# Spline attention: four head pairs in one program, sums inverted per row block, output projection inside the pipeline

## The diff under test

The four pairs of both images run in one program of 196 blocks, after both projection stages. K and V have two buffers each and the next pair's are loaded during the current one; each block's 64 query columns come by DMA from DRAM instead of a GpSimd copy. ScalarE copies each block's result to `raw`, and its two groups of 32 sum rows onto the output rows of `sums`; VectorE takes the reciprocal of `sums` (128 x 64), GpSimd multiplies, TensorE projects with two matmuls into spare columns of the banks of `right_sides`, and VectorE adds 128 x 128 results to X. Finished parts of X are stored during the last pair. `finish_pair3` is gone.

```diff
-        attention3(nc, m)
-
-        stored = ctx.enter_context(nc.semaphore("stored"))
-        with nc.Block() as block:
-            @block.sync
-            def _(sp):
-                for u in range(UNITS):
-                    sp.dma_start(out[u // 2, (u % 2) * P:(u % 2 + 1) * P].rearrange("c h w -> c (h w)"), m.X[:, u, :]).then_inc(stored, 16)
-                sp.wait_ge(stored, 16 * UNITS)
+        attention3(nc, m, out)
...
+PAIRS3 = 2 * B
+BLOCKS3 = PAIRS3 * TILES3
...
+def pipeline_pairs(eng, stages):
...
+    lags = max(lag for _, lag in stages)
+
+    def edge(k):
+        for fn, lag in stages:
+            if 0 <= k - lag < BLOCKS3:
+                fn(eng, k - lag, (k - lag) % 2, (k - lag) // TILES3)
+    head = lags + lags % 2
+    turns = (TILES3 - head) // 2
+    for p in range(PAIRS3):
+        first = TILES3 * p
+        for k in range(first, first + head):
+            edge(k)
+        with eng.Fori(0, turns) as i:
+            for k in (first + head, first + head + 1):
+                for fn, lag in stages:
+                    fn(eng, 2 * i + (k - lag), (k - lag) % 2, p)
+        for k in range(first + head + 2 * turns, first + TILES3):
+            edge(k)
+    for k in range(BLOCKS3, BLOCKS3 + lags):
+        edge(k)
+
+
...
+def attention3(nc, m, out):
...
-        k.q_dram, k.k_dram = dram("q3_dram", (P, L)), dram("k3_dram", (P, L))
-        k.v_dram = dram("v3_dram", (TILE, TILES, HEADS3 * VW))
-        k.sum_dram, k.rinv_dram = dram("sum3_dram", (2, L)), dram("rinv3_dram", (2, L))
+        k.q_dram = [dram(f"q3_dram{b}", (P, L)) for b in range(B)]
+        k.k_dram = [dram(f"k3_dram{b}", (P, L)) for b in range(B)]
+        k.v_dram = [dram(f"v3_dram{b}", (TILE, TILES, HEADS3 * VW)) for b in range(B)]
             project3(nc, m, b, k)
-            for pair in range(2):
-                with ExitStack() as st:
-                    buf = lambda name, shape: st.enter_context(nc.sbuf_tensor(f"{name}_{b}{pair}", shape, F32))
-                    QO = buf("QO3", [P, L])
-                    kan_attention3(nc, m, b, pair, k, QO)
-                    finish_pair3(nc, m, b, pair, k, QO)
+        kan_attention3(nc, m, k, out)
...
+        K = [sb(f"K{r}", [P, 4, SUB]) for r in range(2)]
+        V = [sb(f"V{r}", [TILE, TILES, 2, VW]) for r in range(2)]
...
+        raw, sums = sb("raw", [P, QT3]), sb("sums", [P, QT3])
+        o = [sb(f"o{r}", [P, QT3]) for r in range(2)]
...
+        yp = up[:, :, SUB:SUB + QT3]
...
+                def load_pair(p):
+                    bb, pair = p // 2, p % 2
+                    rows = k3.k_dram[bb][VW * pair:VW * (pair + 1), :].rearrange("p (g j c) -> p g j c", g=4, j=2)
+                    for j in range(2):
+                        sp.dma_start(K[p % 2][VW * j:VW * (j + 1), :, :], rows[:, :, j, :]).then_inc(loaded, 16)
+                    sp.dma_start(V[p % 2][:, :, :, :].rearrange("p j h c -> p j (h c)"), k3.v_dram[bb][:, :, 2 * VW * pair:2 * VW * (pair + 1)]).then_inc(loaded, 16)
+
+                def store(bb, cols):
+                    for f in range(HALVES):
+                        sp.dma_start(out[bb, f * P:(f + 1) * P].rearrange("c h w -> c (h w)")[:, cols], m.X[:, HALVES * bb + f, cols]).then_inc(out_stored, 16)
+
+                stores = 0
+                for T in range(BLOCKS3):
+                    p, t = T // TILES3, T % TILES3
+                    bb, pair = p // 2, p % 2
+                    if T >= 2:
+                        sp.wait_ge(s_made, 4 * (T - 2) + 12)
+                    for j in range(2):
+                        sp.dma_start(q[T % 2][VW * j:VW * (j + 1), :], k3.q_dram[bb][VW * pair:VW * (pair + 1), QT3 * t:QT3 * (t + 1)]).then_inc(q_ready, 16)
+                    if T == 0:
+                        load_pair(0)
+                    sp.wait_ge(q_ready, 32 * (T + 1))
+                    if t == 6 and p + 1 < PAIRS3:
+                        sp.wait_ge(loaded, 48 * (p + 1))
+                        if p >= 1:
+                            sp.wait_ge(s_made, 4 * TILES3 * p + 8)
+                            sp.wait_ge(weighed, 7 * TILES3 * p + 2)
+                        load_pair(p + 1)
+                    if T == 2 * TILES3 + 8:
+                        sp.wait_ge(x_added, 2 * TILES3 + 4)
+                        store(0, slice(0, L))
+                        stores += HALVES
+                    if p == 3 and t % 7 == 6 and t > 6:
+                        c = t // 7 - 1
+                        sp.wait_ge(x_added, 3 * TILES3 + 7 * (c + 1) + 4)
+                        store(1, slice(CHUNK * c, CHUNK * (c + 1)))
+                        stores += HALVES
+                sp.wait_ge(x_added, BLOCKS3 + 4)
+                store(1, slice(CHUNK * (CHUNKS - 1), L))
+                stores += HALVES
+                sp.wait_ge(loaded, 48 * PAIRS3)
+                sp.wait_ge(out_stored, 16 * stores)
 
-                def stage_q(eng, t, r):
-                    eng.wait_ge(s_made, 4 * t + 4)
-                    eng.tensor_copy(q[r][:, :], QO[:, bass.ds(QT3 * t, QT3)]).then_inc(q_ready, 1)
+                def divide(eng, t, r, p):
+                    eng.wait_ge(inverted, t + 1)
+                    eng.wait_ge(y_made, t + 1)
+                    eng.tensor_tensor(o[r][:, :], raw[:, :], sums[:, :], ALU.mult).then_inc(divided, 1)
...
-                        order.append((stage_q, -1))
+                        order.append((divide, 3))
...
                 def scores(g):
-                    def stage(eng, t, r):
+                    def stage(eng, t, r, p):
                         if g == 0:
-                            eng.wait_ge(q_ready, t + 1)
...
                 def right_side(g):
-                    def stage(eng, t, r):
...
+                        if g == 0:
+                            eng.wait_ge(x_added, t + 1)
...
-                            eng.wait_ge(placed, t + 1)
+                            eng.wait_ge(placed, 3 * t + 3)
...
+                def project_out(eng, t, r, p):
+                    eng.wait_ge(divided, t + 2)
+                    eng.wait_ge(right_gated, 4 * t + 16 if not isinstance(t, int) else min(4 * t + 16, 4 * BLOCKS3 + 1))
+                    for f in range(HALVES):
+                        mm = eng.matmul(yp[:, f, :], k3.wo[:, p % 2, f, :], o[r][:, :], start=True, stop=True)
+                    mm.then_inc(y_made, 1)
...
+                                      (scores(1), 0), (project_out, 4), (right_side(3), 1), (turn(1), 2), (weigh(0), 2), (turn(2), 2),
...
+                def add_output(eng, t, r, p):
+                    eng.wait_ge(y_made, t + 3)
+                    X = m.X[:, HALVES * (p // 2):HALVES * (p // 2 + 1), bass.ds(QT3 * (t - TILES3 * p), QT3)]
+                    eng.tensor_tensor(X, X, yp, ALU.add).then_inc(x_added, 1)
+
+                def invert(eng, t, r, p):
+                    eng.wait_ge(placed, 3 * t + 6)
+                    eng.reciprocal(sums[:, :], sums[:, :]).then_inc(inverted, 1)
...
+                    order += [(add_tanh(g3), l3)] + [(invert, 3)] * (g == 2) + [(times_x(g3), l3), (left(g3, 0), l3), (clip(g, 0), 0), (left(g3, 1), l3),
...
+                    if g == 1:
+                        order.append((add_output, 4))
...
+                def place(eng, t, r, p):
                     eng.wait_ge(weighed, 7 * t + 9)
-                    eng.copy(QO[:, bass.ds(QT3 * t, QT3)], op[:, 0:QT3]).then_inc(placed, 1)
+                    eng.wait_ge(divided, t + 1)
+                    eng.copy(raw[:, :], op[:, 0:QT3]).then_inc(placed, 1)
+                    for h in range(2):
+                        eng.copy(sums[VW * h:VW * h + HD3, :], op[VW * h + HD3:VW * (h + 1), 0:QT3]).then_inc(placed, 1)
...
+                act.wait_ge(margin_set, 1)
+                act.sem_inc(placed, 3)
...
-def finish_pair3(nc, m, b, pair, k3, QO):
...
```

More of the change, by code:

```diff
@@ L1269, in _ @@
                     sp.wait_ge(kept_a, 2 * k + 1)
[L1270 removed]
+                    sp.dma_start(k3.q_dram[b][:, cols], Q[:, cols]).then_inc(stored, 16)
                     sp.wait_ge(kept_a, 2 * k + 2)
[L1272 removed]
+                    sp.dma_start(k3.k_dram[b][:, cols], K[:, cols]).then_inc(stored, 16)
                     sp.wait_ge(kept_v, k + 1)
[L1274 removed]
+                    sp.dma_start(k3.v_dram[b][:, 4 * k:4 * k + 4, :], V[:, 4 * k:4 * k + 4, :, :].rearrange("p j h c -> p j (h c)")).then_inc(stored, 16)
                 sp.wait_ge(stored, 16 * 3 * CHUNKS)
@@ L1318, in _, with kan_attention3 @@
                     mm.then_inc(made, 1)
-def kan_attention3(nc, m, b, pair, k3, QO):
+def kan_attention3(nc, m, k3, out):
     QUART = L // 4
@@ L1325, in kan_attention3 @@
     with ExitStack() as st:
[L1326 to L1331, removed]
+        sem = st.enter_context(signals(nc, "a3"))
+        sb = lambda name, shape: st.enter_context(nc.sbuf_tensor(f"a3_{name}", shape, F32))
+        ps = lambda name, shape: st.enter_context(nc.psum_tensor(f"a3_{name}", shape, F32))
```

(95 more changed lines are left out.)

13 lines of the change are left out of this document (4 added, 9 removed).

## The program it belongs to

```python
q, k, v = proj(Wq), proj(Wk), proj(Wv)         # 4 heads of 32, N = 3136 pixels
sim = q @ k / sqrt(32)
xs = clip(sim, -6, 6)
kan = base_w * silu(xs) + b_splines(xs) @ coef  # piecewise cubic, elementwise
attn = softmax(kan, axis=-1)
out = attn @ v
x = x + einsum('bihw,ci->bchw', out, Wo)
```

## The kernel as it stood

| | |
|---|---|
| median of 3 runs | 8172.36 us |
| the profiled execution's own time | 8168.91 us |
| its span | 8166.7 us |
| VectorE (DVE) busy | 6371.5 us, 78% |
| TensorE (PE) busy | 6481.2 us, 79% |
| ScalarE (ACT) busy | 5610.8 us, 69% |
| GpSimd (POOL) busy | 5404.1 us, 66% |
| granted TensorE clock, mean | 0.944 |

### One profiled run, no edit

One profiled execution on the slowest core, in us unless ns is written; L12 is line 12 of the kernel. 1 busy time (PEld: TensorE's weight loads), 2 busy tenths in 40 slices (PEclk: granted clock), 3 DMA queues, 4 the chain that ended last, 5 costly groups with the idle time before them and its releaser, 6 DMA issues. The chain is left out here.

```text
span 8166.7 us, 163535 instructions
## 1 busy us (share of the span) xinstructions
PE 6481.2 (79%) x52568; PEld 3958.8 (48%) x52568; DVE 6371.5 (78%) x9272; ACT 5610.8 (69%) x8624; POOL 5404.1 (66%) x3590
## 2 busy tenths in 40 slices
PE   5676778989858888886888888688888867888886
PEld 3444536767634444443444444344444434444444
DVE  3324294444459999996999999499999969999997
ACT  4425002222249999995999999389999958999996
POOL 3305000000049999995999999399999959999995
PEclk7778789999979999997999999899999989999998
DMA  1001000000020000001000000200000010000001
GB/s 65 20 6 34 0 0 0 0 0 0 0 56 0 0 0 0 0 0 33 0 0 0 0 0 0 64 1 0 0 0 0 0 32 1 0 0 0 0 0 40
DMA packets 44711, 72.23 MB, mean 9 GB/s; under 512 B 8928, under 2 KB 40448, under 8 KB 42016
## 3 DMA queue, kind: packets, MB, share of 16 engines
q1 hardware_dynamic: 41296, 70.25, 3.2%
q10 hardware_dynamic: 3288, 0.33, 0.0%
HBM read 50.69 MB, written 19.73 MB: 9 GB/s over the span
## 5 line engine op out<-in xcount | busy, mean ns | idle before, releaser
L1396 POOL TENSOR_TENSOR a_s<-a_s,a_v 128x784 f32<-128x784 f32 x1568 | 2910.1, 1856 | 349.8 <-ACT a_s L1580 349.8
L1433 PE MATMUL a_right_sides<-a_s,diag_d 128*128 128x392 f32 x6272 | 2306.1, 511 | 9.2 <-POOL a_s L1396 5.1
L1433 PEld LDWEIGHTS a_right_sides<-a_s,diag_d 128*128 128x128 f32 x6272 | 1140.7, 192 | 1166.8 <-issue 297.2
L1512 DVE SCALAR_TENSOR_TENSOR a_kan<-a_s,spline_c,a_kan 128x784 f32<-128x784 f32 x1568 | 1620.1, 1033 | 82.7
L1389 POOL TENSOR_TENSOR a_inner<-a_inner,a_x 128x784 f32<-128x784 f32 x784 | 1458.5, 1860 | 0.0
L1571 ACT ACTIVATE a_v<-a_a 128x784 f32<-128x784 f32 x1568 | 1331.5, 851 | 1.0
L1580 ACT ACTIVATE a_s<-a_v 128x784 f32<-128x784 f32 x1568 | 1330.4, 851 | 0.0
L1445 PE MATMUL a_turned<-ident,a_prob 128*112 128x128 f32 x5488 | 884.6, 284 | 536.3 <-ACT a_probT L1587 529.8
L1422 PE MATMUL a_scores<-a_K,a_q 32*64 32x392 f32 x6272 | 711.9, 523 | 521.0 <-DVE a_kan L1494 391.5
L1555 ACT ACTIVATE a_scores<-a_x 128x784 f32<-128x784 f32 x784 | 649.5, 828 | 533.6 <-DVE a_x L1485 531.8
L1485 DVE TENSOR_SCALAR a_x<-a_scores 128x392 f32<-128x392 f32 x1568 | 872.1, 557 | 131.4 <-PE a_scores L1422 131.4
(11 more groups left out here) (180 smaller groups left out, 6596.5 us busy)
## 6 DMA issues: line engine op xcount, KB each, us to landing
rows<-bias_rows_dram SPq DMA_DIRECT2D x112, 91.0 KB
X<-in_x_dram SPq DMA_DIRECT2D x4, 1568.0 KB, 16.5
v_dram<-V SPq DMA_DIRECT2D x14, 448.0 KB, 3.1
a_K<-k_dram SPq DMA_DIRECT2D x8, 784.0 KB, 9.5
QO<-q_dram SPq DMA_DIRECT2D x8, 784.0 KB, 12.7
a_V<-v_dram SPq DMA_DIRECT2D x4, 1568.0 KB, 22.3
f_R<-rinv_dram SPq DMA_DIRECT2D x8, 784.0 KB, 7.7
out_dram<-X SPq DMA_DIRECT2D x4, 1568.0 KB, 10.2
```

Of the source, the lines that this page charges most:

```text
L1396: eng.tensor_tensor(s, s, v, ALU.mult).then_inc(cubed, 1)
L1433: mm = eng.matmul(up[:, j, 0:SUB], steps[i][:, :], cubes[g][:, SUB * j:SUB * (j + 1)], start=(i == 0), stop=(i == 1))
L1512: eng.scalar_tensor_tensor(F, banked((s1, s2)[j][g][:, :]), c[:, 3 + j:4 + j], F, ALU.mult, ALU.add).then_inc(left_added, 1)
```

## Measured

The kernel now needs 2.8% less time.

The changed kernel takes 7942.0 us (median of 4 runs, 7938.62 to 7943.62) against 8171.19 us before in the same comparison: a ratio of 0.9718, 95% interval 0.9701 to 0.9735. The profiled execution spans 7940.4 us; before it was 8166.7.

A forecast was written before the change was run, and what follows sets the result against it. VectorE was taken to set the pace inside a head pair. From 8172 us, 314 us of stops and end were subtracted and 137 us of new VectorE work added, giving 7995 us, between 7945 and 8065.

The forecast's parts named there:

- VectorE sets the pace within a pair: Inside a head pair VectorE is busy 742.5 of 760 us, more than any other engine; a block takes 27.68 us.
- The stops between head pairs: Boundaries between head pairs: 91 us each, 273 us for three, removed; another 44 us, the second image's projection stage, only moves.
- The end after the last block: After the last block's result is copied, 51 us remain; about 10 us should be needed, so 41 are saved.
- The work added on VectorE: In each of 196 blocks, a reciprocal of about 0.55 us and an addition of about 0.28; with overlap 0.7, or 137 us.
- The way to slower: Projection ahead of a right-side product opens a VectorE wait every block; 1.8 us a block in total, 8211 us; slower: chance 0.04.

## Review

### Why the prediction missed by 53 us, in the right direction

The main cause of the measured outcome is that the three stops between head pairs and the tail of the last are gone: 318 + 42 us of the profiled span, of which 35 come back as the moved projection stage and 99 as new work on VectorE in 195 block steps. That leaves the 226 us by which the span shrank; the timed runs say 229. Of the 49 us by which 226 passes the forecast 177, 38 are new work that was forecast too dear, 10 the stops and the moved stage, and 1 the end.

**VectorE sets the pace within a pair.** It held: in 760 us of whole blocks VectorE is busy for 743.8 us after the change and 742.5 before, more than any other engine. The other engines had room for their added work: after the change ScalarE is busy for 698 us and GpSimd for 707.

**The stops between head pairs, forecast at 273 us for three boundaries, with 44 more for the second image's projection stage, which only moves.** This held within 10 us: 283 were gained, 318 less the 35 that the stage adds at its new place. What a stop of 91 us was made of: with the pipeline emptied and refilled after each pair, but everything else as in the changed kernel, the kernel took 95 us more, 32 us a boundary in its trace. With K and V loaded only at that point as well it took 124 us more, so an exposed load of 2.35 MB is another 10 us. The remaining 49 us a boundary were not run by themselves. The trace before shows in them the trip of the sums through DRAM (16 us, 3731 to 3747), the scaling and projection (15 us) and about 11 us more of loading, as the old program loaded 4.7 MB; some 7 us stay open. So a third of a stop was emptying and filling, and more than half was work and loading between the programs.

**The end after the last block, forecast to give 41 us.** It gave 42.

**The work added on VectorE, a reciprocal and an addition in every block, forecast at 0.7 us a block or 137 us.** This step failed: the block grew by 0.51 us, 99 us in all, and these 38 us are most of the miss. Both durations were right (0.546 us for a forecast of 0.55, 0.283 for 0.28). The prediction took 0.1 us off their sum for overlap, and the traces show 0.39 less. Each of the two starts 0.09 us before its predecessor's end, so the overlap counts twice: 0.20 + 0.46 us of distance. The reciprocal stands where VectorE otherwise pauses for its own result, so it fills 0.13 us of idle time, and the instruction behind it is 0.08 us shorter. That gives 0.44 us, and the median block grew by 0.46; most of the other 0.05 of the mean are seven waits of about 1.1 us for right-side products, each beside a stretch of TensorE's lower clock. The runs bear it out: without the reciprocal the kernel took 53 us less, and not the 90 of its distance alone. With the reciprocal out of the pause, directly behind the addition to X, the median block took 0.14 us more (0.15 by the distances) and the kernel 48 us more, the rest in the main waits for right-side products at the lower clock. With both instructions placed in such pauses the kernel took 7897 us, 46 less, for the same work.

The Trainium skill (VectorE: DVE Perf Modes, section "The DRAIN you can't avoid") says of a chain of eight tensor copies that a semaphore after each cost nothing extra over one after the last. For the instructions here the traces differ, and they decide: two of these 128 x 784 instructions start 1.07 or 1.15 us apart when the second waits for the first's result, and the next one starts after 0.94 or 0.95 when it does not.

**The way to slower: a wait in every block, since the projection stands ahead of a right-side product.** It did not open. VectorE's waits for the right-side products are 7.3 us in 5300, in 7 blocks; without the addition that depends on the projection they are 7.4 us. Whether those seven come from the projection's matmuls was not tested.

**The range, 7945 to 8065 us.** Its lower end allowed for 50 us less than the sum, and the miss was 53. The prediction looked for waits that the new instructions might open and allowed for them upward, but did not look for pauses that they might fill, though the timeline before shows them: 1.07 and 1.15 us between starts where 0.94 would do.

### What to carry to other kernels

Price a new instruction on the engine that sets the pace by the distances between starts that it adds, read from the timeline at the place where it will stand: behind an instruction whose successor waits for its result, the first 0.13 to 0.20 us were free here, and moving two instructions into such pauses gave 46 us. Price a stop between pipelined programs by the once-a-block line, first to last against blocks times the pace; here it was 91 us, of which about 32 were emptying and filling. Work that costs 0.4 us of such an engine in each of 49 blocks is then cheaper than one stop.

### What the runs showed of the hardware

- A VectorE instruction that directly follows a reciprocal of 128 x 64 lasts 0.95 to 0.96 us instead of 1.03 to 1.04, in three places and with three different instructions (lines 1566, 1559 and 1577). Why was not tested.
- A reciprocal of 128 x 64 f32 lasts 0.546 us on VectorE and one of 128 x 4 lasts 0.177: about 6 ns for each element of a partition, (546 - 177) / 60. An addition with one operand in PSUM lasts 0.283 us for 128 x 128 and 0.620 for 128 x 448: about 1 ns.
- TensorE's granted clock fell from 2.4 to 1.2 GHz behind two short waits, of 1.14 and 0.41 us with 0.65 us of matmuls between them, in some blocks and not in others with the same waits. The Trainium skill (TensorE: Matmul & The Clock Gate, section "A second HAM failure mode: psum-queue depth-cycling") tells of a clock that goes up and down from frequent short idle times between groups of matmuls in another kernel; the traces agree, with 48 falls between 2500 and 7800 us, each with a wait of VectorE behind it, in the order that has both waits, and 7 in the order that has only the first.
